# Attention stage with head sums once a batch and a Newton step in place of a power; expert one-hots of 64 and 16 columns

## What was changed

In the attention stage the tables of head values are turned with a permuted identity into 36 columns each, so that both halves of a batch lie in one PSUM bank; one reciprocal and one product then serve the batch. The power on 128x16 becomes a first value by logarithm and exponential on ScalarE and one Newton step of four small operations on GpSimd. The additions of epsilon move from VectorE to GpSimd, or into a 9th column of the sum of squares. Some tasks change their slot, and waits that another wait implies are dropped. ScalarE's function tables are named by hand in three places. In the expert layer the index is split into 64 by 16 in place of 32 by 32, so the weight tables lie on 64 partitions and are moved in a quarter as many pieces of double width; the order of the tail's tasks on TensorE, ScalarE and VectorE changes.

```diff
...
+    OW = E + 1
...
+    DOWN = 2.0 ** -60
...
+    XW, YW = 2 * NK, NK // 2
...
-        rs = ring("rs", 2, [T, MC, CG])
-        oa = ring("oa", 2, [T, 2, MC, CG, E])
+        rs = sb1("rs", [T, 2 * MC, CG])
+        oa = ring("oa", 2, [T, 2 * MC, CG, E])
         od = ring("od", 2, [T, 2, 2, CG * E])
-        osq = sb1("osq", [T, H, E])
+        osq = sb1("osq", [T, H, E + 1])
         oss = sb1("oss", [T, H])
-        ovar = sb1("ovar", [T, H])
+        lnv = sb1("lnv", [T, H])
+        guess = sb1("guess", [T, H])
+        newton = ring("newton", 3, [T, H])
...
-        def w_ps(p, h, q, jj):
+        def w_ps(p, h, u, top):
             at = W_BANK[p] + 2 * h
-            return psum[NK * q:NK * q + NK, at:at + 2, :].rearrange("p a (b jj j) -> p jj j a b", jj=JJ, j=JP)[:, jj]
-        def w_rows(w, h, q, jj):
-            return w[NK * jj:NK * jj + NK, :, :, :].rearrange("p j a (h b q) -> p h q j a b", h=2, q=4)[:, h, q]
-        DIRECT = range(2, 4)
+            return psum[XW * u:XW * u + XW, at:at + 2, :].rearrange("p a (b top j) -> p top j a b", top=2, j=JP)[:, top]
+        def w_rows(w, h, u, top):
+            return w[XW * top:XW * top + XW, :, :, :].rearrange("p j a (h b u) -> p h u j a b", h=2, u=2)[:, h, u]
...
-        oh_ps = bank[1]
+        oh_ps = bank[1][:, 0:2 * MC * CG * OW]
+        turned_at = lambda m: bank[1][:, CG * OW * m:CG * OW * m + 128]
...
                     pool.wait_ge(sub_in, 32)
                 b = i - 7
                 if live(b):
-                    pool.wait_ge(s1["ovar_ok"], b + 1)
-                    nc.gpsimd.tensor_tensor(orstd[:, :], ovar[:, :], neg_half[:, :], ALU.pow).then_inc(s1["orstd_ok"], 1)
+                    pool.wait_ge(s1["guess_ok"], b + 1)
+                    pool.wait_ge(s1["oss_ok"], b + 1)
+                    nc.gpsimd.tensor_tensor(newton[0][:, :], oss[:, :], guess[:, :], ALU.mult).then_inc(s1["newton_ok"], 1)
+                    pool.wait_ge(s1["newton_ok"], 3 * b + 1)
+                    nc.gpsimd.tensor_tensor(newton[1][:, :], newton[0][:, :], guess[:, :], ALU.mult).then_inc(s1["newton_ok"], 1)
+                    pool.wait_ge(s1["newton_ok"], 3 * b + 2)
+                    nc.gpsimd.tensor_scalar(newton[2][:, :], newton[1][:, :], -0.5 * DOWN ** 1.5, 1.5 * DOWN ** 0.5, ALU.mult,
+                                            ALU.add).then_inc(s1["newton_ok"], 1)
+                    pool.wait_ge(s1["newton_ok"], 3 * b + 3)
+                    nc.gpsimd.tensor_tensor(orstd[:, :], newton[2][:, :], guess[:, :], ALU.mult).then_inc(s1["orstd_ok"], 1)
                     pool.wait_ge(s1["orstd_ok"], b + 1)
-                    wait(pool, s1["oT_ps"], b)
                     nc.gpsimd.tensor_tensor(on[:, :, :], od_heads(b), orstd[:, :].unsqueeze(2).to_broadcast([T, H, E]),
                                             ALU.mult).then_inc(s1["on_ok"], 1)
                 b = i - 3
...
                     pool.wait_ge(s1["od_ok"], b + 1)
                     wait(pool, s1["oss_ok"], b)
-                    nc.gpsimd.tensor_tensor(osq[:, :, :], od_heads(b), od_heads(b), ALU.mult).then_inc(s1["osq_ok"], 1)
+                    nc.gpsimd.tensor_tensor(osq[:, :, 0:E], od_heads(b), od_heads(b), ALU.mult).then_inc(s1["osq_ok"], 1)
                 b = i - 8
                 if live(b):
+                    pool.wait_ge(s1["mv1_ok"], b + 1)
+                    nc.gpsimd.tensor_scalar(ve1[:, :], mv1[:, 1:2], EPS, 1.0, ALU.add, ALU.mult).then_inc(s1["ve1_ok"], 1)
+                    nc.gpsimd.tensor_scalar(nmu1[:, :], mv1[:, 0:1], -1.0, 0.0, ALU.mult, ALU.add).then_inc(s1["nmu1_ok"], 1)
                     pool.wait_ge(s1["ve1_ok"], b + 1)
+                    wait(pool, s1["x1_late"], b - X1_LATE)
                     nc.gpsimd.tensor_tensor(rstd1[:, :], ve1[:, :], neg_half[:, 0:1], ALU.pow).then_inc(s1["rstd1_ok"], 1)
...
                     if b < X1_LATE:
+                        pool.wait_ge(s1["nmu1_ok"], b + 1)
                         pool.wait_ge(s1["rstd1_ok"], b + 1)
-                        wait(pool, s1["y2_ok"], b - 3)
-                        nc.gpsimd.tensor_scalar(x1[b % 4][:, :], y1[:, :], mv1[:, 0:1], rstd1[:, :], ALU.subtract,
+                        nc.gpsimd.tensor_scalar(x1[b % 4][:, :], y1[:, :], nmu1[:, :], rstd1[:, :], ALU.add,
...
+            nc.scalar.preload_act_table_set("natural_log_exp_and_others")
             act.wait_ge(ident_in, 16)
             copy(ident_h[:, :], ident[:, :]).then_inc(wt_done, 1)
+            columns = ident[:, :].rearrange("p (g e) -> p g e", e=VW)
+            copy(ident_p[:, 0:CG * OW].rearrange("p (g e) -> p g e", e=OW), columns[:, :, 0:OW])
+            copy(ident_p[:, CG * OW:128].rearrange("p (g e) -> p g e", e=VW - OW), columns[:, :, OW:VW]).then_inc(perm_ok, 1)
...
-                wait(act, s1["oh_ps"], 2 * (b - 1) + n + 1)
...
-                        wait(act, s1["pv_ps"], 4 * (b - 1) + k // 2 + 1)
...
+                    b = i - 7
+                    if c == 0 and live(b):
+                        act.wait_ge(s1["lnv_ok"], b + 1)
+                        nc.scalar.activation(guess[:, :], lnv[:, :], ACT.Exp, scale=-0.5).then_inc(s1["guess_ok"], 1)
+                    b = i - 6
+                    if c == 7 and live(b):
+                        act.wait_ge(s1["oss_ok"], b + 1)
+                        nc.scalar.activation(lnv[:, :], oss[:, :], ACT.Ln, scale=DOWN).then_inc(s1["lnv_ok"], 1)
...
-                        wait(act, s1["p2T_ps"], b)
...
-                        wait(act, s1["pv_ps"], 4 * (b - 5))
...
-                    if c == 5 and live(b):
+                    if c == 6 and live(b):
...
-                    if c == 7 and live(b):
+                    if c == 6 and live(b):
...
+                    nc.scalar.preload_act_table_set("gelu_and_others")
...
+                    nc.scalar.preload_act_table_set("exp_and_others")
...
-            def choice(p):
+            def choice(p, between=()):
...
+                for q, h in between:
+                    extract(q, h, range(2))
...
-            def extract(p, h, quarters):
+            def extract(p, h, parities):
                 act.wait_ge(s2["w_ps"], 2 * p + h + 1)
-                for q in quarters:
-                    for jj in range(JJ):
-                        last = copy(w_rows(wsb[p], h, q, jj), w_ps(p, h, q, jj))
+                for u in parities:
+                    for up in range(2):
+                        last = copy(w_rows(wsb[p], h, u, up), w_ps(p, h, u, up))
                 last.then_inc(s2["wsb_ok"], 1)
...
             normed(0)
...
             scores(1)
             choice(0)
             turned(0)
-            choice(1)
-            extract(0, 0, range(4))
+            choice(1, [(0, 0)])
+            extract(0, 1, range(2))
             turned(1)
-            extract(0, 1, range(4))
             for h in range(2):
-                extract(1, h, range(0, DIRECT[0]))
+                extract(1, h, range(1))
...
-            def head_sums(b, n):
-                dve.wait_ge(s1["oh_ps"], upto(b, 2, n + 1))
-                nc.vector.reciprocal(rs[n][:, :, :], oh[:, :, :, E]).then_inc(s1["rs_ok"], 1)
-            def head_values(b, n):
-                dve.wait_ge(s1["rs_ok"], upto(b, 2, n + 1))
-                wait(dve, s1["od_ok"], b - 1)
-                nc.vector.tensor_tensor(oa[b % 2][:, n, :, :, :], oh[:, :, :, 0:E],
-                                        rs[n][:, :, :].unsqueeze(3).to_broadcast([T, MC, CG, E]), ALU.mult).then_inc(s1["oa_ok"], 1)
-            oh = oh_ps.rearrange("q (n g e) -> q n g e", n=MC, e=VW)
+            def head_sums(b):
+                dve.wait_ge(s1["oh_ps"], upto(b, 2, 2))
+                nc.vector.reciprocal(rs[:, :, :], oh[:, :, :, E]).then_inc(s1["rs_ok"], 1)
+            def head_values(b):
+                dve.wait_ge(s1["rs_ok"], b + 1)
+                nc.vector.tensor_tensor(oa[b % 2][:, :, :, :], oh[:, :, :, 0:E],
+                                        rs[:, :, :].unsqueeze(3).to_broadcast([T, 2 * MC, CG, E]), ALU.mult).then_inc(s1["oa_ok"], 1)
+            oh = oh_ps.rearrange("q (n g e) -> q n g e", n=2 * MC, e=OW)
             for i in range(STEPS):
                 for c in range(SLOTS):
                     if c == 0 and live(i - 6):
-                        head_sums(i - 6, 1)
-                    if c == 6 and live(i - 5):
-                        head_sums(i - 5, 0)
+                        head_sums(i - 6)
                     b, k = stream(AT_MAX, i, c)
                     if live(b):
...
-                        if k == 0:
-                            wait(dve, s1["mxl_ok"], b - 1)
...
-                    if c == 0 and live(i - 6):
-                        head_values(i - 6, 1)
-                    if c == 6 and live(i - 5):
-                        head_values(i - 5, 0)
+                    if c == 1 and live(i - 6):
+                        head_values(i - 6)
...
-                        dve.wait_ge(s1["xb_ok"], b // CHUNK + 1)
```

(143 more changed lines are left out.)

11 lines of the change are left out of this document (5 added, 6 removed).

## What the kernel has to compute

```python
q, k, v = jnp.split(x @ w_qkv.T, 3, axis=-1)          # 16 heads, 2 maps of 4 dims; v has 8 dims a head
...
o = a1 - lam * a2                                      # a1, a2: softmax attention of the two maps
o = o * rsqrt(mean(square(o), axis=-1) + EPS) * sub_norm_w * (1.0 - LAMBDA_INIT)
x = layernorm(x + o @ w_proj.T + b_proj)
x = layernorm(x + softmax(x @ ctx.T) @ ctx)
...
xn = batch_norm(x)                                     # mean and variance over all 32 * 128 rows
sim = einsum(xn @ w_q.T, keys)                         # 8 heads, 2 halves, 32 keys each
sx, ix = top_k(sim[0], 8); sy, iy = top_k(sim[1], 8)
scores, pk = top_k(sx[:, None] + sy[None, :], 8)       # 8 of 64 pairs
idx = (ix * 32 + iy)[pk]                               # 1,024 experts
y = sum(gelu(x @ key_in[idx]) * softmax(scores) * key_out[idx])
x = layernorm(x + y)
```

## The kernel as it stood

| | before |
|---|---|
| time, median of 3 runs | 446.16 us (445.19 to 453.47) |
| the profiled execution's own time | 446.08 us |
| its span on the slowest core (core 2) | 444.3 us |
| busy share PE, DVE, ACT, POOL | 77%, 80%, 68%, 60% |
| 256 row-max reductions, DVE | 170.2 us |
| 32 powers of 128x16, POOL | 93.8 us, 2931 ns each |
| chain of waits, 345 to 358 us | the last batch's cross attention, batch norm and scores |
| chain of waits, 358 to 444 us | the expert layer: top 8, one-hots, weight tables, results, last norm |

### One profiled run, no edit

One profiled execution on the slowest core, in us unless ns is written; L12 is line 12 of the kernel. 1 busy time (PEld: TensorE's weight loads), 2 busy tenths in 40 slices (PEclk: granted clock), 3 DMA queues, 4 the chain that ended last, 5 costly groups with the idle time before them and its releaser, 6 DMA issues. The chain is left out here.

```text
span 444.3 us, 14487 instructions; the slowest of 8 cores (430.6 to 444.3 us)
## 1 busy us (share of the span) xinstructions
PE 340.4 (77%) x4987; PEld 215.9 (49%) x4987; DVE 356.3 (80%) x1280; ACT 302.5 (68%) x764; POOL 266.4 (60%) x361
## 2 busy tenths in 40 slices
PE   2578999999899999989999989999988640031553
PEld 1244545556465556555565546655667510021553
DVE  5446578899889999989999987998575579993976
ACT  3335679899778899878988876977832622019871
POOL 1113055877968888898788887798893110760211
PEclk9999999999779999989999986999996985555558
DMA  3885557885445794835469644440000200000000
GB/s 84 180 172 102 92 101 135 125 170 97 52 50 72 74 194 53 119 41 86 51 102 114 88 86 50 52 53 4 4 1 1 96 1 0 1 4 3 1 4 25
DMA packets 89795, 30.44 MB, mean 69 GB/s; under 512 B 75516, under 2 KB 88828, under 8 KB 89596
## 3 DMA queue, kind: packets, MB, share of 16 engines
q1 hardware_dynamic: 89580, 29.45, 41.2%
q10 hardware_dynamic: 144, 0.07, 0.1%
HBM read 11.94 MB, written 0.26 MB: 27 GB/s over the span
## 5 line engine op out<-in xcount | busy, mean ns | idle before, releaser
L759 DVE TENSOR_REDUCE nmax<-psum 128x4 f32<-128x512 f32 x256 | 170.2, 668 | 21.4 <-PE psum L1130 19.7
L561 ACT ACTIVATE p<-psum 128x512 f32<-128x512 f32 x256 | 148.2, 610 | 16.5 <-PE psum L1136 15.4
L1130 PE MATMUL psum<-k,q 32*128 32x128 bf16 x1024 | 96.6, 231 | 26.6 <-DVE nmax L759 14.8
L1130 PEld LDWEIGHTS psum<-k,q 32*128 32x128 bf16 x1024 | 57.7, 97 | 96.1 <-DVE nmax L759 49.2
L1136 PE MATMUL psum<-q,k 32*128 32x128 bf16 x1024 | 99.3, 226 | 1.1 <-ACT p L561 1.0
L415 POOL TENSOR_TENSOR orstd<-ovar,neg_half 128x16 f32<-128x16 f32 x32 | 93.8, 2931 | 1.3 <-DVE ovar L832 1.3
L1085 PE MATMUL psum<-p,vp 128*32 128x256 f32 x1024 | 75.6, 417 | 0.3 <-ACT p L561 0.2
L1136 PEld LDWEIGHTS psum<-q,k 32*128 32x128 bf16 x1024 | 59.8, 97 | 3.9 <-ACT p L561 2.2
L446 POOL TENSOR_TENSOR qk_parts<-qk_rest,qk_parts 128x128 bf16<-128x128 f32 x32 | 14.5, 454 | 65.4 <-ACT qk_parts L512 65.4
L512 ACT ACTIVATE pv_s<-psum 128x512 f32<-128x512 f32 x64 | 39.0, 610 | 12.5 <-PE psum L1085 12.5
L512 ACT ACTIVATE qk_parts<-psum 128x384 bf16<-128x384 f32 x64 | 27.9, 488 | 28.2 <-PE psum L1163 28.0
(11 more groups left out here) (149 smaller groups left out, 682.8 us busy)
## 6 DMA issues: line engine op xcount, KB each, us to landing
xT_all<-in_xT SPq DMA_DIRECT2D x4, 512.0 KB, 4.6
x_all<-in_x SPq DMA_DIRECT2D x4, 512.0 KB, 5.5
cT_all<-in_ctxT SPq DMA_DIRECT2D x4, 480.0 KB, 4.3
c_all<-in_ctx SPq DMA_DIRECT2D x4, 480.0 KB, 4.9
iota_t<-const_iota SPq DMA_DIRECT2D x1, 1024.0 KB, 4.7
k<-qk_parts SPq DMA_TRANSPOSE x32, 4.5
q<-qk_parts SPq DMA_TRANSPOSE x32, 4.1
gel<-in_L_ffn_key_in SPq DMA_DIRECT2D x4, 128.0 KB, 3.8
```

Source lines behind the costliest of these rows:

```text
L561: nc.scalar.activation(p32[:, k, :], st_bank[k % 2][:, :], ACT.Exp, scale=SCALE).then_inc(s1["exp_ok"], 1)
L759: nc.vector.tensor_reduce(nmax[b % 2][:, MC * k:MC * k + MC], s_bank[k % 2][:, :].rearrange("q (g k) -> q g k", g=MC), AX.X, ALU.max, nega ...
L1130: last_s = mm(s_bank[at % 2][:, cols], q4[scored % DEEP][rows, slot, :], k4[scored % DEEP][rows, slot, :], start=True, stop=True)
```

## A guess before measuring

The prediction took VectorE's order of work as the pipeline's lever, with TensorE the floor close below. From 446 us it took 7 us for the pipeline and 7 us for the expert tail: 432 us, range 420 to 442.

## Timing with the edit

Faster: a run takes 6.2% less time than it did.

The changed kernel takes 415.84 us (median of 10 runs, 414.9 to 421.41) against 445.68 us (438.97 to 453.83) in the same sessions: ratio 0.9378, 95% interval 0.9326 to 0.943. That is 30 us less by the medians and 28 us by the ratio. Forecast were 432 us and 420 to 442 us: the direction was right, the gain half of what came. In some executions the cores of one die run longer for a reason outside the kernel; the ratios leave those out, the medians do not.

A forecast was written before the change was run, and what follows sets the result against it.

The forecast's parts named there:

- 7 in the attention pipeline: Attention pipeline: 0.2 to 0.3 us per batch counted as gained, 7 us over 32 batches.
- 6 to 7 in the expert tail: Expert tail: fewer, wider copies save some 5 us, fewer direct products 2.8 us, added integer steps cost 1 us twice.
- The power on 128x16 frees GpSimd, which does not set the end: Attention pipeline: replacing the power frees GpSimd, busy 34.7 of 40 us, but GpSimd does not set the end; no gain counted.
- 0.8 us less VectorE work a batch: Pipeline: joined head sums and three moved additions save VectorE 0.8 us; TensorE waits for maxima only 0.5 us per batch.
- VectorE's order of work is the lever: Pipeline: TensorE's only large idle time is for VectorE's row maxima, 10.5 us in 200, so VectorE's order decides.
- the 1.1 us assumed: Expert tail: four copies of 64x512 at about 1.1 us replace sixteen of 620 ns; some 5 us go.
- the direct products: Expert tail: the last eight direct products of 619 ns become two, saving 2.8 us.
- the 1,024 small matmuls: Expert tail: the small matmuls stay as many, so their effect was left at zero.
- The rival: Pipeline: two 1.28 us table loads a batch lengthen the period 1.7 us, about 493 us; slower by over 2% given 0.05.

## Review

### Why the forecast of 432 us caught half of the gain

The change gave 30 us (445.68 to 415.84 us, below the forecast range of 420 to 442 us); 14 were forecast, 7 in the attention pipeline and 6 to 7 in the expert tail. On the slowest core the 29.4 us between the two profiled spans are 25.1 up to the first top 8 and 4.3 in the tail. The direction was right; in the pipeline the reasons given for it were in good part the wrong ones.

**The main cause.** The stream of the 256 row-max reductions measures the pipeline, and the traces of five kernels tell two causes apart. The range is over the eight cores, in us; "addition cut" is GpSimd's bias addition once in eight batches made on 128x64 in place of 128x1024, which leaves the bias out of 120 of 128 columns.

| kernel | with the whole addition | addition cut |
|---|---|---|
| before | 279.8 to 292.2 | 274.3 to 275.9 |
| changed, power back on GpSimd | 275.7 to 279.9 | 261.6 to 265.8 |
| changed | 261.1 to 265.3 | not run |

The median core gains 22 us, from 285.1 to 263.0. About 12 of them are the new order of slots with the joined head sums: that is the step down the right column, 275.4 to 263.2 at the median, with the power in place in both kernels and the clock at 1.00. The other 10 are what the bias addition cost before, stalls and dips of TensorE's clock: the step to the right in the first row, 285.1 to 275.4 at the median. In the changed kernel this cost is absent because the power is gone from GpSimd's queue; with the power back it is 14 to 15 us.

**"The power on 128x16 frees GpSimd, which does not set the end": this step failed, and it hid the largest piece that taking back one part brings out.** With the power put back alone, the changed kernel took 433.35 us, 17.5 us more. Average load was the wrong thing to read: before the change GpSimd was busy 34.7 of 40 us and idle between. What matters is one place in eight batches, where the power (2.96 us) stands in the queue behind the bias addition (2.36 us). There TensorE sat idle for 2.7 us, and the granted clock fell from 1.00 to 0.50, 2.4 to 1.2 GHz, for several us. With the power in place but that addition cut, the same kernel took 418.96 us: 14.4 of the 17.5 us are this collision. The Trainium skill, TensorE: Matmul & The Clock Gate, section What's actually happening, describes a gate that sets the array's clock by how busy the array has been; these windows agree, with the fall behind the idle stretch.

**The dips were in the profile before and were not priced.** The page's row of granted clocks showed them, and the sum had no term for them. On core 2, the slowest, the 256 row maxima lasted 292.2 us, on core 5 without dips 279.8 us: 12.4 us; on the other six cores 4 to 5 us. In the kernel before a dip on core 2 begins where the bias addition stretches a VectorE instruction from 0.33 to 1.66 us; core 5 has the same stretch and no dip, so the stretch does not suffice. With the addition cut there, the profiled execution kept 1.00 from 110 to 270 us on all cores; its median of 436.46 us beside 449.02 us points the same way, but the interval of the ratio touches 1. Taking the power away is not enough by itself. With the Newton step put alone into the kernel before, it took 452.7 us: even cores without a dip from 110 to 270 us needed 287 us for the row maxima, since VectorE waited for a copy of ScalarE that stood behind the new logarithm. With that copy moved ahead it took 449.4 us, and its slowest core still had dips. The gain needs both the short GpSimd queue and the new slots.

**Of 0.8 us less VectorE work a batch, 0.2 to 0.3 us were counted as gained: the reason was wrong and the size too small.** At a clock of 1.00 the pipeline became 15.8 us shorter (279.8 us on core 5 before, 264.0 us on core 2 after), 0.5 us a batch. But VectorE's work was no term in it: with the three small additions of epsilon back on VectorE the kernel took 413.6 us, no more than without. That VectorE's order of work is the lever, as the forecast also said, held. What counted in the head sums was a wait, 12.8 us in 200 us before the reciprocal, which stood in the rows and had no term. With the head sums in two halves at their old slots this wait came back (10.0 us in 160 us), the row maxima lasted 6 us longer on every core, and the kernel took 422.6 us, 7 us more.

**The dropped waits** were given no term and have none: put back, 413.4 us. Of the 12 us of the new order, some 6 are thus the head sums. The other 6 are left by subtraction for the rest, the other moves of slots among it, and which of them counts was not shown. With the power and the two halves both back, one core with a single dip still had its row maxima in 275.5 us, 4.3 us less than before without a dip, so at least that much is real.

**The tail's 6 to 7 us came as 4.3 us.** The copies of 64x512 took 635 ns and not the 1.1 us assumed; the direct products 694 ns. What took back part of the gain is the new order: two VectorE instructions now meet GpSimd's product of weights and gelu values. Timeline after, core 2:

```profile
374.00 2.40 POOL L516 TENSOR_TENSOR wsb<-wsb,gel 128x1024 f32<-128x1024 f32 x1 [6.11 <-ACT wsb L537]
...
374.69 2.80 DVE L943 TENSOR_TENSOR hot<-rankf,iota_t 128x2048 f16<-128x2048 f16 x1 [0.44 <-ACT rankf L537]
...
380.94 2.34 POOL L516 TENSOR_TENSOR wsb<-wsb,gel 128x1024 f32<-128x1024 f32 x1 [4.53 <-ACT wsb L537]
380.97 2.46 DVE L965 TENSOR_TENSOR ij<-iju,mid 128x128 bf16<-128x128 uint32 x1
```

The first takes 1.23 us and the second 0.28 us for the other pair, so 3.7 us were given back on the chain. Before, one instruction met such a product (2.68 in place of 1.21 us), so the new order costs 2.3 us more. And the 1,024 small matmuls, set at zero, hold TensorE 28.9 us in place of 20.2 (their busy time, with weights of 64 columns in place of 32; one takes 195 ns, about as long as before). What that adds to the chain was not measured.

**The rival**, two table loads a batch and some 493 us, did not come about: no load stands in the pipeline.

### What to carry to other kernels

Look in the row of granted clocks for dips, and at what TensorE waited for in the few us ahead of each: a stall that happens once in eight batches costs its own length and can cost the clock behind it. In an engine's queue what counts is the longest run of work that can stand ahead of something urgent, so read two long instructions back to back, and not the busy share: here 2.36 and 2.96 us in a row cost 14 us, at the same load otherwise. Taking work off a busy engine gives nothing while a wait in its program order remains the limit; price the wait that the rows show.

### What was not expected of the hardware

- ScalarE copied 64x512 elements out of PSUM in 635 ns and 32x256 in 620 ns: doubling partitions and elements cost 2%. Both copies read with a stride, of 16 elements in the first and 32 in the second.
- GpSimd with 36.5 of 40 us busy cost the pipeline nothing, and with the same load plus 2.36 us once in eight batches 14.4 us.
- A VectorE instruction of 0.28 us took 2.46 us beside a GpSimd product of 2.34 us: it ended 0.15 us after that one.
- GpSimd's normalization of 128x128 with two scalars a row took 0.80 us as subtraction and product and 0.45 us as addition (of the negated mean) and product. The diff changes this on two instructions a batch; what it gave the pipeline was not measured.
